# Tiles 12 to 15 projected by gathers, the last norm's statistics moved up in step 1, and the lower table copy paced over 16 steps

## The diff under test

Tiles 12 to 15 are no longer projected on TensorE in step 0 of round 1: 16 gathers from the product table, in steps 5, 6 and 7 of round 0, do it. Tiles 24 to 31 take contexts 0 and 1 in two gathers each, as tiles 16 to 23 do, in round 2 (16 gathers more). The copy of the lower half goes out in 16 pieces, one a step over rounds 1 and 2, each behind that step's `e_h2`; the copy of the upper half stays at the start of round 1. In step 1 of rounds 1 to 7 VectorE takes the last norm's statistics and shift ahead of the next sequence's start, GpSimd its root first of all, ScalarE its normalisation ahead of the convolution's SiLU, and TensorE puts two of the eight parts of the second half product, in place of one, ahead of the transpose of cy. In step 0 of each round GpSimd takes the roots of the tiles ahead of the late gathers.

```diff
@@ -65,8 +65,13 @@
 STATS_FIRST = [[], [], [], [], [], [0, 1], [2, 3], [4, 5]]
 HALVES = {0: ([], [], [0, 1, 2, 3]), 1: ([4, 5], [], [6, 7]), 2: ([8], [], [9, 10, 11]), 3: ([12], [], [13, 14, 15]), 4: ([16], [], [17])}
 BLOCKS = {1: [2, 3], 2: [4, 5], 3: [6, 7], 4: [8]}
-DIRECT = {(0, 5): [8, 9], (0, 6): [10, 11], (1, 0): [12, 13, 14, 15]}
-COPY_ORDER = [(q, n) for q in (2, 3, 0, 1) for n in range(4)]
+DIRECT = {(0, 5): [8, 9], (0, 6): [10, 11]}
+EARLY_PROJECTED = {5: [0], 6: [1], 7: [2, 3]}
+PROJECTED_FIRST = range(12, 16)
+COPY_HIGH = [(q, n) for q in (2, 3) for n in range(4)]
+COPY_LOW = {(n, k): (n - 1, k) for n in (1, 2) for k in range(8)}
+APART = 4 * STEPS
+PIECES = [8, 8, 4, 4]
 LORA = {5: ([], [], [0, 1]), 6: ([], [2], [3, 4]), 7: ([], [5], [6, 7])}
 LORA_EARLY = {(0, 6): [0, 1], (0, 7): [3, 4], (1, 0): [6, 7]}
 LORA_MID = {6: [2], 7: [5]}
@@ -382,17 +387,21 @@
             sp.dma_start(la, lora_a).then_inc(s_lora, 16)
             def copy_rows(q, n):
 
-                rows = slice((VOCAB + 1) * q + 256 * n, (VOCAB + 1) * q + (256 * n + 256 if n < 3 else VOCAB + 1))
+                w = VOCAB // PIECES[q]
+                rows = slice((VOCAB + 1) * q + w * n, (VOCAB + 1) * q + (w * n + w if n < PIECES[q] - 1 else VOCAB + 1))
                 if q < 2:
                     sp.dma_start(comb_lo[rows, 0:VOCAB], tok_wt[rows, :]).then_inc(s_cw[q], 16)
                 else:
                     sp.dma_start(comb_hi[rows.start - HALF:rows.stop - HALF, 0:VOCAB], tok_wt[rows, :]).then_inc(s_cw[q], 16)
 
-            for q, n in COPY_ORDER:
+            for q, n in COPY_HIGH:
                 copy_rows(q, n)
 
             def body(r):
                 for k in range(r.steps()):
+                    if (r.n, k) in COPY_LOW:
+                        sp.wait_ge(e_h2, STEPS * (r.p - 1) + k + 1)
+                        copy_rows(*COPY_LOW[(r.n, k)])
                     if r.end_late(k) and r.n >= 2:
                         tau = STEPS * (r.p - 1) + k - 2
                         sp.wait_ge(e_out, 2 * tau + 2)
@@ -411,7 +420,7 @@
             sp.wait_ge(s_cp[0], 16 * 7)
             sp.wait_ge(s_cp[1], 16 * 4)
             for q in range(ORDER):
-                sp.wait_ge(s_cw[q], 64)
+                sp.wait_ge(s_cw[q], 16 * PIECES[q])
 
 
         @block.gpsimd
@@ -438,6 +447,12 @@
                 after(pool, s_g[t % STEPS], 64 * (t // STEPS) + 16 * q)
                 gather(G[:, t % RING, 0:VOCAB], tok_wt, idx_sb[:, t, q:q + 1], s_g[t % STEPS])
 
+            def projected_ahead(t):
+
+                if t < 2 * STEPS:
+                    return 0
+                return 32 * (t // STEPS - 2) + (64 if STEPS + t % STEPS in PROJECTED_FIRST else 0)
+
             def projected(t, q):
 
                 last = ((q + 1) * (VOCAB + 1) - 1) // 512
@@ -447,7 +462,7 @@
                     pool.wait_ge(s_ptl, 16)
                 if q == 0:
                     pool.wait_ge(s_fill, t + 1)
-                after(pool, s_gp[t % STEPS], 16 * q)
+                after(pool, s_gp[t % STEPS], projected_ahead(t) + 16 * q)
                 gather(G[:, t % RING, VOCAB:WIDE], ptab[0:(q + 1) * (VOCAB + 1), :], idx_sb[:, t, q:q + 1], s_gp[t % STEPS])
 
             def whole(t, q):
@@ -455,11 +470,11 @@
                 if q == 0:
                     pool.wait_ge(s_fill, t + 1)
                 for n in (0, 1) if q < 2 else (2, 3):
-                    pool.wait_ge(s_cw[n], 64)
+                    pool.wait_ge(s_cw[n], 16 * PIECES[n])
                 pool.wait_ge(s_cp[0], 16 * 7)
                 pool.wait_ge(s_cp[1], 16 * 4)
-                if t < 3 * STEPS:
-                    pool.wait_ge(s_gp[t % STEPS], 32)
+                if t < APART:
+                    pool.wait_ge(s_gp[t % STEPS], projected_ahead(t) + 32)
                 after(pool, s_g[t % STEPS], 64 * (t // STEPS) + 16 * q)
                 if q < 2:
                     gather(G[:, t % RING, :], comb_lo, idx_sb[:, t, q:q + 1], s_g[t % STEPS])
@@ -497,14 +512,18 @@
 
                         for t, q in r.early_tokens(k, part):
                             tokens(t, q)
-                        if part == T and r.n == 1:
+                        if r.first and part == T:
+                            for q in EARLY_PROJECTED.get(k, []):
+                                for t in PROJECTED_FIRST:
+                                    projected(t, q)
+                        if part == T and r.n in (1, 2):
                             for t, q in r.gathers(k, E):
-                                if q < 2 and t >= 2 * STEPS:
+                                if q < 2 and 2 * STEPS <= t < APART:
                                     projected(t, q)
                         for t, q in r.gathers(k, part):
                             if t < 2 * STEPS:
                                 continue
-                            if t < 3 * STEPS and q < 2:
+                            if t < APART and q < 2:
                                 tokens(t, q)
                                 if part == T:
                                     projected(t, q)
@@ -518,11 +537,13 @@
                         for t in r.stats_at(0):
                             if t % STEPS == STEPS - 1:
                                 rstd("i", 1, i_mv, i_ve, i_rs, t, t % STEPS)
+                    if r.ffn_first(k):
+                        rstd("l", TPS, l_mv, l_ve, l_rs, 2 * (p - 1) + k)
                     if r.layers:
                         rstd("c", TPS, c_mv, c_ve, c_rs, STEPS * p + k)
                     if r.ffn(k) and not r.ffn_first(k) and not (r.first and k == 1):
                         rstd("f", TPS, f_mv, f_ve, f_rs, STEPS * p + k - 1)
-                    if r.last(k):
+                    if r.last(k) and not r.ffn_first(k):
                         rstd("l", TPS, l_mv, l_ve, l_rs, 2 * (p - 1) + k)
                     if r.first and k == 0:
                         for t in (4, 5):
@@ -544,12 +565,19 @@
                         rstd("f", TPS, f_mv, f_ve, f_rs, 0)
                         for t in (6, 7):
                             tokens(t, 3)
+                    def roots_of_tiles():
+
+                        for t in r.stats_at(k):
+                            if not (k == 0 and t % STEPS == STEPS - 1):
+                                rstd("i", 1, i_mv, i_ve, i_rs, t, t % STEPS)
+
+                    if k == 0:
+                        roots_of_tiles()
                     if r.ffn_first(k + 1) and k == 0:
                         rstd("f", TPS, f_mv, f_ve, f_rs, STEPS * p + k)
                     gathers(T)
-                    for t in r.stats_at(k):
-                        if not (k == 0 and t % STEPS == STEPS - 1):
-                            rstd("i", 1, i_mv, i_ve, i_rs, t, t % STEPS)
+                    if k > 0:
+                        roots_of_tiles()
             rounds(pool, body)
 
 
@@ -644,8 +672,6 @@
                         act.wait_ge(f_zT, uf + 1)
                         after(act, f_f1, 4 * uf)
                         nc.scalar.activation(fzh[:, :], TF[:, :], ACT.Copy, scale=ZUP).then_inc(f_zh, 1)
-                    if r.ffn_first(k):
-                        x_conv()
                     for i in r.lora_early(k):
                         dense_high(i)
                     if r.last(k):
@@ -656,6 +682,8 @@
                             o = slice(P * t + 1, P * t + P)
                             last = nc.scalar.activation(lzn[:, o], fy[:, o], ACT.Identity, bias=nm[:, t:t + 1], scale=rs["l"][:, t:t + 1])
                         last.then_inc(l_z, 1)
+                    if r.ffn_first(k):
+                        x_conv()
 
                     def last_high():
                         act.wait_ge(l_zT, 2 * (p - 1) + k + 1)
@@ -992,12 +1020,14 @@
                             project()
                         z_end()
                     set_up(1)
+                    if r.ffn_first(k) and dense:
+                        end_half(1, 0, 2)
                     if r.layers:
                         pe.wait_ge(c_y, u + 1)
                         if r.last(k):
                             pe.wait_ge(l_zl, 2 * (p - 1) + k + 1)
                         turn(TC, cy, TPS).then_inc(c_yT, 1)
-                    if dense:
+                    if dense and not r.ffn_first(k):
                         end_half(1, 0, 1)
                     if r.ffn(k) and not (r.first and k == 1):
                         pe.wait_ge(f_y, uf + 1)
@@ -1012,7 +1042,7 @@
                         if dense:
                             end_half(1, 3)
                     elif dense:
-                        end_half(1, 1)
+                        end_half(1, 2 if r.ffn_first(k) else 1)
                     set_up(2)
                     if r.first and k == 5:
                         pe.wait_ge(s_max, 3)
@@ -1240,6 +1270,7 @@
 
                     if r.ffn_first(k):
                         z_ffn()
+                        stats_last()
                     if r.first and k == 1:
```

(28 more changed lines are left out.)

## What the kernel has to compute

```python
h = b + sum(Wt[q][ctx[..., q]] for q in range(4))      # 8192 tokens, 4 table rows of 1024 each
a = layernorm(h) @ Win.T + bin                           # 1024 -> 128
for p in layers:                                         # 4 layers
    y = silu(layernorm(a)*l1w + l1b)
    a = a + sconv(y) * scl                               # complex recurrence along the 512 tokens
    a = a + silu((layernorm(a)*l2w + l2b) @ w1.T + b1) @ w2.T + b2
h = h + layernorm(a) @ Wout.T + bout
h = h + layernorm(h) @ (W + sum_e c_e*s_e*B_e@A_e).T + bias     # 1024 -> 1024
```

## Baseline

| | |
|---|---|
| time, median of 3 runs (lowest, highest) | 1748.73 us (1747.22, 1748.91) |
| profiled execution: its own time, its span | 1752.13 us, 1750.2 us |
| TensorE matmul busy | 1544.6 us (88%) |
| VectorE busy | 1347.6 us (77%) |
| GpSimd busy | 913.4 us (52%) |
| ScalarE busy | 534.0 us (31%) |
| gathers from the token table (GpSimd, L431) | 80, mean 1641 ns |
| gathers from comb_hi / comb_lo (GpSimd, L431) | 96, mean 1623 ns / 80, mean 1734 ns |

### Profiler output for the unedited kernel

One profiled execution on the slowest core, in us unless ns is written; L12 is line 12 of the kernel. 1 busy time (PEld: TensorE's weight loads), 2 busy tenths in 40 slices (PEclk: granted clock), 3 DMA queues, 4 the chain that ended last, 5 costly groups with the idle time before them and its releaser, 6 DMA issues.

```text
span 1750.2 us, 21484 instructions
## 1 busy us (share of the span) xinstructions
PE 1544.6 (88%) x7059; PEld 802.9 (46%) x7059; DVE 1347.6 (77%) x3224; ACT 534.0 (31%) x723; POOL 913.4 (52%) x957
## 2 busy tenths in 40 slices
PE   3478877779988699989998999899989999999999
PEld 2344443344444355545554455445545554455444
DVE  7536476858876688988888889888988898888443
ACT  3222232333322233343334333333333333222200
POOL 5724454337766366756665666566656665222100
PEclk9789988899999899999999999999999999999999
DMA  9986995446976286848674777477756773000001
GB/s 225 227 262 196 292 255 101 125 116 133 209 138 123 53 156 137 154 79 160 138 151 81 147 146 148 89 139 143 150 99 131 142 152 78 25 25 31 30 37 49
DMA packets 82422, 230.78 MB, mean 132 GB/s; under 512 B 8572, under 2 KB 19076, under 8 KB 81416
## 3 DMA queue, kind: packets, MB, share of 16 engines
q0 software_dynamic: 39168, 146.82, 47.4%
q1 hardware_dynamic: 41416, 79.45, 12.7%
q10 hardware_dynamic: 1728, 3.15, 0.5%
HBM read 191.63 MB, written 54.55 MB: 141 GB/s over the span
## 4 chain that ended last, share of the span: by engine, by line
PE 51%; DMA 14%; DVE 13%; POOL 12%; issue 8%; ACT 3%; POOLq 0%; DVEq 0%; SPq 0%; ACTq 0%
PE FO L905 8%; PE FO L906 8%; PE FO L907 8%; PE TF L923 8%; POOL G L431 4%; DMA G<-tok_w 3%; DMA G<-comb_hi,idx_hi 3%; DMA G<-tok_wt,idx_sb 2%; PE FW L729 2%; DMA G<-ptab,idx_sb 2%; PE FO L780 2%; PE TC L729 2%; PE TF L729 2%; DMA out<-AR 2%; ACT fg L686 2%
## 5 line engine op out<-in xcount | busy, mean ns | idle before, releaser
L905 PE MATMUL FO<-we,ezT 128*128 128x512 f16 x1024 | 391.9, 383 | 0.0
L906 PE MATMUL FO<-we,ezT 128*128 128x512 f16 x1024 | 391.6, 382 | 0.0
L907 PE MATMUL FO<-we,ezT 128*128 128x512 f16 x1024 | 391.0, 382 | 0.0
L923 PE MATMUL TF<-fg,w 128*128 128x512 f32 x512 | 243.6, 598 | 0.0
L431 POOL DMA_INDIRECT G<-comb_hi,idx_hi x96 | 155.8, 1623 | 75.4 <-DMA G<-comb_hi,idx_hi 37.4
L632 ACT ACTIVATE conv<-TC,par 128x512 f32<-128x512 f32 x64 | 49.8, 778 | 467.4 <-PE TC L729 467.4
L1339 DVE TENSOR_TENSOR_SCAN conv<-sm,conv 128x512 f32<-128x512 f32 x128 | 176.5, 1420 | 12.0 <-POOL conv L535 11.3
L431 POOL DMA_INDIRECT G<-comb_lo,idx_sb x80 | 138.7, 1734 | 76.3 <-DMA G<-comb_lo,idx_sb 32.9
L431 POOL DMA_INDIRECT G<-tok_wt,idx_sb x80 | 131.3, 1641 | 72.5 <-DMA G<-tok_wt,idx_sb 44.6
L907 PEld LDWEIGHTS FO<-we,ezT 128*128 128x128 f16 x1024 | 100.9, 99 | 123.1 <-issue 4.2
L686 ACT ACTIVATE fg<-F1a,b1p,sm 128x512 f32<-128x512 f32 x128 | 99.5, 777 | 182.3 <-PE F1a L828 181.9
(11 more groups left out here) (234 smaller groups left out, 2933.1 us busy)
## 6 DMA issues: line engine op xcount, KB each, us to landing
out<-AR SPq DMA_DIRECT2D x58, 256.0 KB, 5.0
out<-oh SPq DMA_DIRECT2D x58, 256.0 KB, 2.9
we<-tok_w SPq DMA_DIRECT2D x8, 1024.0 KB, 17.2
G<-tok_w SPq DMA_DIRECT2D x8, 1024.0 KB, 13.0
comb_hi<-tok_wt SPq DMA_DIRECT2D x6, 1024.0 KB
comb_lo<-tok_wt SPq DMA_DIRECT2D x6, 1024.0 KB
we<-ffn_wt SPq DMA_DIRECT2D x4, 1024.0 KB, 8.8
comb_hi<-tok_wt SPq DMA_DIRECT2D x2, 1028.0 KB
```

The source lines that it names most:

```text
L905: mm(FO[:, o], zh, we[:, v, 0, o], start=v == 0, stop=False)
L906: mm(FO[:, o], zh, we[:, v, 1, o], start=False, stop=False)
L907: last = mm(FO[:, o], zl, we[:, v, 0, o], start=False, stop=v == VC - 1)
L923: return mm(TF[:, :], w2[:, Lf, c, :], fg[:, c, :], start=c == 0, stop=c == FC - 1)
```

## A guess before measuring

TensorE was taken to bound the steady steps, except an output store behind copies at the turn and TensorE's waits in step 1. Terms: 25 + 9 + 17 - 11 - 4 = 36 us off 1748.7, giving 1713 us, range 1692 to 1736.

## On the chip

Faster: a run takes 2.5% less time than it did.

The changed kernel takes 1705.16 us (median of 4 runs, 1697.88 to 1707.11) against 1748.33 us (1747.22 to 1748.91): a ratio of 0.9746, 95% interval 0.9717 to 0.9775, or 43.2 us less. The profiled execution took 1705.83 us, its span is 1704.0 us. The 1705 us lie inside the forecast range. Where they came from was forecast in good part wrongly.

A forecast was written before the change was run, and what follows sets the result against it.

The forecast's parts named there:

- The paced copy leaves the store free: Turn from round 1 to 2: the output store no longer sits behind table copies, 25 of 38.2 us gained.
- 9 of the 12.9 us of the direct projection come back: Step 0 of round 1: tiles 12 to 15's projection leaves the chain; 9 us gained, as other waits come up.
- The last norm's earlier place, 17 us: Step 1 of 7 rounds: earlier statistics and added filler cut TensorE's 2.56 and 1.55 us waits, 17 us gained.
- Round 2's steps become like round 1's, 11 us lost: Round 2: 16 added gathers and a copy piece a step lengthen seven steps by 1.6 us, 11 us lost.
- 4 us in round 0 for the added gathers: Round 0: roots queue behind the 16 added gathers on GpSimd, 4 us lost.

## Afterwards

### Why the prediction was right in sum and wrong in its largest term

The forecast was 1713 us, 1692 to 1736; the kernel took 1705.16 us. It summed up five terms. How far each kernel has come is read from the starts of its end sums, one VectorE instruction for each of the 64 tiles, eight in a round; "the turn" is the step from the last end sum of round 1 to the first of round 2.

**The main cause of the 43.2 us is the shape of the copy's pieces, not the pacing.** The combined tables are copied in quarters of 1025 rows. Before, each quarter went in three pieces of 256 rows and one of 257. In the trace of before the DMA engines stand at 26 GB/s and 6.4% of 16, one engine's worth, from 335 to 360 us, and the tail drags on beside the gathers at 10.7 GB/s (0.64 MB from 480 to 540 us). SyncE's output store at the end of round 1 was issued behind that tail and took 38.1 us to land; VectorE stood 12.94 us before the first end sum of round 2. The change cuts each of the two lower quarters into eight pieces, the last of 129 rows, and the stall was gone. With the copies of before put back whole into the changed kernel, it took 1739.93 us against 1744.64 us for the kernel before on that chip: nearly all of the gain gone. With those same large, unpaced copies and only the odd row of each quarter sent by itself, it took 1692.7 us.

The Trainium skill has the rule on its page "DMA: Bandwidth & Descriptors", section "Why a DMA increments its semaphore by 16 and not by 1": a DMA runs on the largest number of engines up to 16 that divides the slowest dimension on both sides. By that rule 256 rows go over 16 engines, 129 over three, and 257, a prime, over one. The traces agree for 257 (0.06 of 16 engines, 26 GB/s), and for 256 so far as the copies' queue alone moved 268 GB/s, about ten times as much, beside gathers; no run here isolates 129.

**"The paced copy leaves the store free": the step that failed.** The forecast gave 25 us to the pacing. The stall did end, and by nearly the amount counted: 18.2 us at the turn and 4.7 in the step before it. But with the pacing alone taken out the kernel took 1700.65 us, no more than with it. The forecast saw rightly that the store sat behind the copies, and then took their early issue for the reason, where it was the slow tail of the 257-row pieces. That the sum came out is luck in this term: the diff that paced the lower copy also cut its quarters into eight. Whether pacing alone would have freed the store from pieces of 257 rows was not tried. The sign was there to be read: the 26 GB/s after 335 us, at a time when nothing else used the DMA engines, can't be contention.

**"9 of the 12.9 us of the direct projection come back".** Right at first sight: the kernel is 16.8 us ahead at the second end sum, 8.9 at the third. But 7.0 of the 16.8 come from other parts, since with the direct projection alone put back the second end sum was still 7.0 us ahead of the kernel before. And the term that was taken off for other waits of step 0 was a different wait: between the first two end sums the gathers gave the whole 12.9 us (18.65 against 31.57 us with the projection back), and a step later GpSimd came earlier to the first gather from the upper table and waited 8.22 us there for the copy, whose upper quarters still have 257-row pieces. With the odd rows sent by themselves this wait is gone and the step takes 21.50 us in place of 29.25. With the direct projection alone put back the kernel took 1709.49 us, 4.3 us more, less than the spread of the changed kernel's runs (1697.88 to 1707.11 us).

**"The last norm's earlier place, 17 us".** Near: with it alone put back the kernel took 1717.68 us, 12.5 us more; from round 3 to round 7 its place is 13.5 us of the 15.9 gained between the same two end sums (829.2 us before, 813.3 after, 826.8 with the old place). TensorE's waits of 2.56 and 1.55 us in step 1 became 0 and 0.26.

**"Round 2's steps become like round 1's, 11 us lost".** Too dear: between its first end sum and round 3's, round 2 lost 6.5 us. GpSimd rose to 16.82 us in 21, but TensorE stayed at 20.77: in the middle steps the gathers found room. The long steps of round 1 that served as the model went with a DMA share of 0.98; round 2 ran at 0.85. (The 17.73 us of GpSimd in round 1 that the forecast set beside it belong to 25 us, not 21.) Nearly all of the 6.5 us was lost in its last two steps, where TensorE waited 3.86 us for work behind a root that GpSimd computes after its gathers. No run takes the gathers added in round 2 out alone.

**"4 us in round 0 for the added gathers".** Not resolved: the first end sum starts at 351.49 us, and at 348.43 us with the direct projection back, but at 351.84 us in the kernel before, which has no such gathers, and between 350.10 and 354.90 us in the other kernels that have them.

The parts do not add up: taken out one by one, copies, last norm and direct projection lose 34.8, 12.5 and 4.3 us, 51.6 in all, against 43.2 gained. (The 34.8 compare two chips; set against the kernel before on its own chip, the copies are worth 38.5.) That fits the fixed moment at the turn: with the slow copies the end sum of tile 8 stood at 577.58 us before and at 580.68 us with the other parts of the change in place, so what the other parts win ahead of it counts only once the copies are fast.

Open is whether the paced copy costs a few us (1705.16 against 1700.65 us, timed in separate sessions), and whether the delayed store would have been cured on another queue: that was tried only in a kernel that had no stall any more. In the kernel with the copies of before put back, a store on ScalarE's queue landed in 6.9 us and one on SyncE's, issued 15 us later, in 51.0; this speaks for it.

### What to carry to other kernels

Look at the DMA share when a large copy is queued and little else runs: about 1/16 at a few tens of GB/s (here 0.06 and 26) points to one engine doing the work, and then the row count of the piece is the first thing to change, not the time of its issue. Send an odd row by itself. Keeping stores that something waits for off the queue of bulk copies is worth a try; no run here shows what it gives. When a term of a sum is "it waits behind X", ask why X is slow before crediting a change to X's timing; and where a fixed moment ends a stage, gains ahead of it are worth nothing until that moment moves.

### What the runs showed of the hardware that was not expected

Copies in DRAM with one row more a piece (257 rows of 4 KB for 256) left a tail at 26 GB/s with nothing else moving, and at 10.7 GB/s beside gathers, where the queue with pieces of 256 rows and single rows moved 268 GB/s beside gathers. Such a piece blocks more than itself: SyncE stood 36.50 us in issuing a 256 KB store some 40 us after its last copy had been issued, and this store landed after 51.0 us, while one issued 15 us earlier on ScalarE's queue landed in 6.9.
